# Tiles of a normalisation on two engines, q in halves, and other moves in a fused two-layer transformer kernel

## The chip, the cores and the metric

The kernel runs as one program on the 8 cores of a Trainium2 chip. Each core computes 128 rows of the output; no core waits for another. The time is the device time of the slowest core, in microseconds (us), for one launch.

## What is computed

The input x is 2 x 512 rows of 128 numbers. Two layers of three blocks are added to it in turn. The reference, cut to its frame:

```python
x = x + L0_attn(layernorm(x))            # linear recurrence over 512 rows, 16 heads of 8
x = x + L0_xattn(layernorm(x), ctx)      # 16 heads of 8, 77 context rows, softmax
x = x + L0_ffn(layernorm(x))             # 8 experts, the best two of a row by the router
x = x + L1_attn(layernorm(x))            # moving average, gates, laplace attention
x = x + L1_xattn(ctx, layernorm(x))      # 8 heads of 64, 589 keys
x = x + L1_ffn(layernorm(x))             # weights of three values, 8-bit rows

# L0_xattn, per head:   softmax((x Wq^T) k^T / sqrt(8)) v, then Wout
# L0_ffn, the router:   logits = x @ router_w^T ; softmax ; top 2 ; scores / their sum
```

## The kernel before, in words

The engines' programs are written out by hand in blocks (`tensor`, `vector`, `scalar`, `gpsimd`, `sync`); each engine does its instructions in the written order, and semaphores (`wait_ge`, `then_inc`) tie them together. Nothing reorders them. Every core keeps all of x, 8 tiles of 128 rows in `X` (batch 0: tiles 0 to 3, batch 1, which is its own: tiles 4 to 7), and computes both batches up to the second layer.

**Start.** TensorE runs filler products of a constant tile (`stream(bank, n)`, L784) until x lands. `variances` (L1283 to L1288) takes statistics, GpSimd raises to the power -0.5 (`rsqrt`, L369), VectorE makes the shift -mean*rstd (`shifts`, L1305), ScalarE writes the normalised tiles `Z` (`normal`, L493), TensorE turns them (`turn`, L794). VectorE scans them (`scans`, L1322), ScalarE squares the result (`squares`, L508); TensorE makes the block's output (`outputs`, L820) and the mean squares (`mean_squares`, L829); `add_scaled` (L1357) adds it to X.

**Ahead of the first cross attention.** For each batch: statistics of X (`variances(1, b)`), `rstd`, `shifts(1, b)`, four tiles of Z on ScalarE (`normal(1, b)`), turned by TensorE, copied (`x1_out`, L523), multiplied by Wq (`make_q`, L854), and split into a high and a low half-precision part (`high_q`, L528, ScalarE; `low_q`, L1366, VectorE), which signals `x_low`. GpSimd adds a bias row to X after each normalisation (`bias_x`, L430, 128 x 512 numbers), right behind `rstd(1, 1)` in its order for batch 0.

**First cross attention.** 16 units u of a tile and two pairs of strips give scores for the row maxima (`scores0`, L879; `max0`, L1383). Four halves h of two tiles: scores turned the other way (`products0`, L918), the maxima turned (`turn_neg`, L900) and subtracted (`less_max`, L931), the exponential (`exp0`, L551), the values and the sums (`values0`, L948), the division (`divide0`, two times `rd` L1403 and `oT` L1404), the output product (`out0`, L957), its addition to X (`add_out0`, L1459). The turned maxima of half 3 go to the bank that `out0(0)` wrote, so `turn_neg(3)` waits for `x_done` NB + 1, which `add_out0(0)` signals. `variances2`, `normal2`, `turn2` (L969), `high2` and `low2` (L1431), `copy2` (L564) prepare the experts' input for halves 0 and 1; for 2 and 3 it comes later, as one part.

**Experts.** 16 rounds n of `ups(n)` (L1005), `silu`, `hidden` and `downs(n)` (L1020). `router(b)` (L975) multiplies a full-precision copy of the input (`copy2` into `xT`) by the router's weights.

**Last attention.** 8 heads h: `scores1(h)` (L1210), `max1` (L1741), `exp1` (L745), `scale_p` (L1747), `turn_p` (L1217), `copy_p` and `copy_pc`, `values1` (L1228) into bank 6, `copy_o` (L1757), `out1` (L1233). Three pairs of banks hold scores.

Of the kernel before, what the change touches and what calls it, by code (L numbers as in the profile page):

```python
# [50 lines left out]
PASSES = ((0, 0), (0, 1), (1, 0))  # L51
PARTS2 = (slice(0, HP), slice(HP, SEQ), slice(SEQ, 2 * SEQ))
# [53 lines left out]
def program(nc, a, out):  # L106
    ctx = ExitStack()
    with ctx:
# [66 lines left out]
        uphl = sb("uphl", [P, 2, NE, 2 * FE], F16)  # L175
        qk0 = sb("qk0", [P, 3])
# [101 lines left out]
        up_high, up_low = sem("up_high"), sem("up_low")  # L278
        rot_ready = sem("rot_ready")
# [8 lines left out]
        z_ready, zT_ready, xT_ready = sem("z_ready"), sem("zT_ready"), sem("xT_ready")  # L288
        scan_done, sq_done = sem("scan_done"), sem("sq_done")
# [5 lines left out]
        x2_high, x2_low, xT2_copied = sem("x2_high"), sem("x2_low"), sem("xT2_copied")  # L295
# [29 lines left out]
        K_BANK, QK_BANK, V_BANK0, Y_BANK, MS_BANK, Q_BANK = 5, 6, ((3, 0), (4, 0)), (1, 0), 2, (6, 6)  # L325
# [32 lines left out]
        def _(pool):  # L358
# [67 lines left out]
            def bias_x(b):  # L426

                ts = slice(TB * b, TB * b + TB)
                pool.wait_ge(z_ready, NT + TB * (b + 1))
                pool.tensor_tensor(X[:, ts, :], X[:, ts, :], bias[:, BOUT:BOUT + D].rearrange("p (o d) -> p o d", o=1).to_broadcast([P, TB, D]),  # L430
                                   ALU.add).then_inc(bias_added, 1)
# [37 lines left out]
        def _(act):  # L469
# [40 lines left out]
            normal(0, 0)  # L510
            normal(0, 1)
# [6 lines left out]
            normal(1, 0)  # L518

            def x1_out(b):  # L520

                act.wait_ge(zT_ready, NT + TB * (b + 1))
                act.activation(xT[:, SEQ * b:SEQ * b + SEQ], B(Z_BANK[1][b]), ACT.Copy).then_inc(x1_copied, 1)  # L523

            def high_q(b):

                act.wait_ge(q_made, b + 1)
                act.activation(xhl[:, 0, SEQ * b:SEQ * b + SEQ], B(Q_BANK[b]), ACT.Copy, scale=X_UP).then_inc(x_high, 1)  # L528
# [5 lines left out]

            x1_out(0)
            high_q(0)
            normal(1, 1)

# [22 lines left out]
            def copy2(h):  # L561
                act.wait_ge(x2_low, h + 1)
                part = PARTS2[h]
                act.activation(xT[:, part], B(TURN2_BANK[h])[:, 0:part.stop - part.start], ACT.Copy).then_inc(xT2_copied, 1)  # L564

# [19 lines left out]
            x1_out(1)  # L585
            for h in range(HALF):
                copy_negT(h)
                if h == 0:
                    high_q(1)
                    expert_weights(0)  # L590
# [4 lines left out]
                if h == 3:  # L595
                    high2(0)
# [4 lines left out]
            copy2(0)  # L601
            high2(1)
            copy2(1)
# [46 lines left out]
            for n in range(2 * NE):  # L650
# [10 lines left out]
                if n == 6:  # L661
                    copy2(2)
# [110 lines left out]
        def _(pe):  # L773
# [13 lines left out]
            stream(4, 24)  # L787
# [44 lines left out]
            stream(4, 5)  # L832
# [14 lines left out]
            def make_q(b):  # L847

                pe.wait_ge(x1_copied, b + 1)
                if b == 0:  # L850
                    pe.wait_ge(qk_copied0, 1)
                if b == 1:
                    pe.wait_ge(x_low, 1)
                mm(B(Q_BANK[b]), early[:, E_Q:E_Q + D], xT[:, SEQ * b:SEQ * b + SEQ], start=True, stop=True).then_inc(q_made, 1)  # L854

            make_q(0)
            pe.wait_ge(x_done, 1)
            stream(1, 4)
            def score_waits(u):

                pe.wait_ge(x_low, u // (2 * TB) + 1)
                if u == 0:
                    pe.wait_ge(k_low, 1)
                    pe.wait_ge(v0_made, 2)
                if u == 1:
                    pe.wait_ge(ms_ready, 2)
                if 2 <= u < 5:
                    pe.wait_ge(s_used, u - 1)
                if u >= 5:
                    pe.wait_ge(s_used, u)  # L870

            def score_pass(u, p):
# [3 lines left out]
                at = 2 if u in (1, 3) else 4  # L876
# [12 lines left out]
            def turn_neg(h):  # L889

                pe.wait_ge(neg_ready, h + 1)
                if h == 0:
                    pe.wait_ge(identb_set, 1)
                    pe.wait_ge(x1_copied, 2)
                if h == 1:
                    pe.wait_ge(x_low, 2)
# [91 lines left out]
            def ups(n):  # L988
                b, e = n // NE, n % NE
                if n == 0:  # L990
                    pe.wait_ge(up_low, 4)
                    pe.wait_ge(xT2_copied, 1)
                if n == 1:
                    pe.wait_ge(xT2_copied, 2)
# [41 lines left out]
            stream(1, 3)  # L1036
            scores0(2)
            pe.wait_ge(x1_copied, 1)
            turn(1, range(TB, NT))
            scores0(3)  # L1040
            make_q(1)
# [6 lines left out]
            pe.wait_ge(x_low, 2)  # L1048
# [10 lines left out]
            for h in range(1, HALF):  # L1059
# [8 lines left out]
                if last:  # L1068
                    turn2(0)
# [10 lines left out]
                values0(h - 1, 2)  # L1080
            values0(HALF - 1, 0)
# [156 lines left out]
            scores1(1)  # L1238
# [634 lines left out]
```

## Time and profile before

| what | value |
|---|---|
| median of three runs | 173.63 us (173.4 to 185.03) |
| the profiled execution, its own time | 174.39 us |
| its span, slowest core (core 7) | 172.6 us |
| spans of the eight cores | 169.1 to 172.6 us |
| TensorE busy with products | 158.2 us, 92% of the span |
| VectorE busy | 129.2 us, 75% |
| ScalarE busy | 96.2 us, 56% |
| GpSimd busy | 29.1 us, 17% |

The profile's page is of core 7, the slowest. Its own time is 1.8 us more than the span of that core. PE is TensorE, PEld its weight loads, DVE VectorE, ACT ScalarE, POOL GpSimd. A full-precision product stands as two PE rows. L numbers are lines of the kernel before.

### The profile page before, as it was taken

To read this page: it belongs to the slowest core of one execution; us is meant where nothing else is said; L and a number is where in the kernel's file an instruction comes from. 1 tells how busy PE (TensorE), PEld (TensorE's weight loads), DVE (VectorE), ACT (ScalarE), POOL (GpSimd) and SP (SyncE) were. 2 spreads that over 40 slices of the span, in tenths; PEclk is the share of its full clock that TensorE was granted. 3 is DMA by queue.
4 is the path that set the end of the run, shared out by engine and by line. 5 is a ranking of instruction groups with operands and counts; after the bars stand their busy time and mean duration, and the time that the engine had idled before them with its cause. 6 is when DMAs were issued, how large, how long until landed. Compare 5 with 4: busy or idle time off the path is not lost.

```text
span 172.6 us, 3512 instructions; the slowest of 8 cores (169.1 to 172.6 us)
## 1 busy us (share of the span) xinstructions
PE 158.2 (92%) x1304; PEld 106.0 (61%) x1304; DVE 129.2 (75%) x370; ACT 96.2 (56%) x217; POOL 29.1 (17%) x72
## 2 busy tenths in 40 slices
PE   6979988999999989999899999989997599999982
PEld 2336833535556546777677776547964368899871
DVE  0288768678697778995999998779899957774660
ACT  2159155476762645399786979277663625656021
POOL 3073368760001010030002000500003000000110
PEclk9999999999999999999999999999999969999999
DMA  4619995000000000000000000000000000000000
GB/s 83 186 32 277 287 351 235 2 4 0 0 6 4 0 4 0 0 0 6 0 0 4 0 2 0 0 4 0 2 0 0 0 0 4 0 0 4 0 0 15
DMA packets 1832, 6.52 MB, mean 38 GB/s; under 512 B 331, under 2 KB 664, under 8 KB 1432
## 3 DMA queue, kind: packets, MB, share of 16 engines
q1 hardware_dynamic: 1528, 6.15, 11.3%
q10 hardware_dynamic: 288, 0.16, 0.4%
q8 instruction: 10, 0.16, 0.4%
q14 instruction: 6, 0.05, 0.1%
HBM read 6.24 MB, written 0.07 MB: 37 GB/s over the span
## 4 chain that ended last, share of the span: by engine, by line
PE 62%; DVE 19%; ACT 6%; DMA 4%; issue 4%; POOL 3%; DVEq 0%; ACTq 0%
PE banks L1005 12%; PE banks L1020 9%; PE banks L1228 6%; PE banks L948 4%; DMA X<-in_x 4%; PE banks L918 4%; PE banks L1210 3%; PE banks L1217 3%; PE banks L784 2%; POOL rs L369 2%; PE banks L879 2%; PE banks L1031 2%; PE banks L779 2%; DVE mx L1383 2%; PE banks L794 2%
## 5 line engine op out<-in xcount | busy, mean ns | idle before, releaser
L369 POOL TENSOR_TENSOR rs<-ve,half 128x2 f32<-128x2 f32 (+3 forms) x14 | 12.3, 879 | 127.9 <-DVE ve L1415 34.8
L784 PE MATMUL banks<-dense 128*128 128x512 bf16 (+1 forms) x93 | 25.4, 392 | 1.4 <-POOL dense L359 1.3
L1005 PE MATMUL banks<-xhl,uphl 128*128 128x512 f16 x96 | 23.3, 379 | 0.0
L633 ACT ACTIVATE turned<-banks,gate 128x128 f32<-128x128 f32 x60 | 17.3, 381 | 1.8 <-PE banks L1020 1.3
L1020 PEld LDWEIGHTS banks<-w_dn,hid 128*128 128x128 f32 x128 | 16.5, 191 | 2.8 <-issue 1.2
L1020 PE MATMUL banks<-w_dn,hid 128*128 128x128 f32 x128 | 17.1, 276 | 0.2 <-ACT turned L633 0.2
L1383 DVE TENSOR_REDUCE mx<-banks 128x8 f32<-128x616 f32 x16 | 12.7, 797 | 5.1 <-PE banks L879 4.9
L551 ACT ACTIVATE turned<-banks 103x1024 f32<-103x1024 f32 (+1 forms) x16 | 12.2, 810 | 7.0 <-PE banks L931 7.0
L784 PEld LDWEIGHTS banks<-dense 128*128 128x128 bf16 x93 | 9.3, 110 | 11.0 <-issue 4.2
L1005 PEld LDWEIGHTS banks<-xhl,uphl 128*128 128x128 f16 x96 | 9.3, 100 | 8.1 <-issue 0.4
L1500 DVE SCALAR_TENSOR_TENSOR hid<-banks,queries 128x512 f32<-128x512 f32 x16 | 11.0, 685 | 1.1 <-ACT queries L622 1.1
L622 ACT ACTIVATE queries<-banks 128x512 f32<-128x512 f32 x16 | 9.7, 609 | 3.2 <-PE banks L1005 3.1
L1508 DVE TENSOR_TENSOR X<-turned,X 128x512 f32<-128x512 f32 x15 | 10.3, 686 | 1.3 <-ACT turned L633 1.1
L745 ACT ACTIVATE w_up<-banks,mx 128x589 f32<-128x589 f32 x8 | 6.0, 753 | 9.3 <-DVE mx L1742 9.2
L918 PE MATMUL banks<-xhl,KS 32*103 32x256 f16 (+1 forms) x144 | 10.6, 276 | 0.5 <-DVE mx L1383 0.2
L1228 PE MATMUL banks<-late,kvX 128*128 128x128 f32 (+1 forms) x80 | 10.7, 280 | 0.3 <-DVE oT L1757 0.3
L493 ACT ACTIVATE Z<-X,shift,rs 128x128 f32<-128x128 f32 x16 | 6.6, 482 | 7.2 <-DVE shift L1305 7.2
L918 PEld LDWEIGHTS banks<-xhl,KS 32*103 32x103 f16 (+1 forms) x144 | 6.9, 121 | 5.7 <-ACT turned L551 3.2
L1228 PEld LDWEIGHTS banks<-late,kvX 128*128 128x128 f32 (+1 forms) x80 | 9.6, 191 | 1.0 <-issue 0.4
L1283 DVE BATCH_NORM_STATS2 st<-X 128x6 f32<-128x128 f32 x20 | 4.4, 281 | 7.7 <-DMA X<-in_x 7.6
L879 PE MATMUL banks<-KS,xhl 32*128 32x308 f16 x96 | 8.6, 291 | 0.9 <-DVE xhl L1366 0.6
L1210 PE MATMUL banks<-kvhl,qkhl 128*128 128x512 f16 (+1 forms) x48 | 8.1, 311 | 0.0
(271 smaller groups left out, 316.7 us busy)
## 6 DMA issues: line engine op xcount, KB each, us to landing
bias<-in_rows SPq DMA_DIRECT2D x1, 1152.0 KB, 12.7
w_up<-in_up SPq DMA_DIRECT2D x1, 1024.0 KB, 10.9
w_heads<-in_heads SPq DMA_DIRECT2D x1, 1024.0 KB, 15.4
w_mid<-in_mid SPq DMA_DIRECT2D x1, 676.0 KB, 7.7
X<-in_x SPq DMA_DIRECT2D x2, 256.0 KB, 7.0
w_dn<-in_down SPq DMA_DIRECT2D x1, 512.0 KB, 11.7
w_ffn<-in_ffn SPq DMA_DIRECT2D x1, 512.0 KB, 13.5
early<-in_early SPq DMA_DIRECT2D x1, 487.0 KB, 8.2
```

The costliest lines, as they stand in the source:

```text
L369: pool.tensor_tensor(o, i, half[0:o.shape[0], 0:o.shape[1]], ALU.pow).then_inc(done, 1)
L551: act.activation(pT0[0:rows, h % 2, c0:c0 + n, 2 * j:2 * j + 2, :].rearrange("p c j q -> p j c q"), banks[0:rows, 2 * j:2 * j + 2, 0:n * H ...
L633: ins = act.activation(weighted[:, n % 2, P * i:P * i + P], B(DOWN_BANK[n % 2])[:, P * i:P * i + P], ACT.Copy, scale=gate[:, t, e:e + 1])
L784: mm(B(o)[:, 0:width], dense[:, 0:P], dense[:, 0:width], start=True, stop=True)
L879: ins = mm(B(at + i)[:, 0:M_COLS], xhl[strip, x, P * t:P * t + P], KS[strip, m, t // TB, :], start=(p == 0), stop=(p == 2))
L918: mm(B(2 * j + i)[0:CH_ROWS[c], HP * k:HP * k + HP], KS[strip, m, h // 2, CH_AT[c]:CH_AT[c] + CH_ROWS[c]], xhl[strip, x, HP * h:HP * h + H ...
L1005: ins = mm(o, uphl[:, w, e, FE * s:FE * s + FE], xhl[:, x, SEQ * b:SEQ * b + SEQ], start=(p == 0), stop=(p == 2))
L1020: ins = mm(B(DOWN_BANK[n % 2])[:, P * i:P * i + P], hid[:, n % 2, P * i:P * i + P], w_dn[:, e, :], start=True, stop=True)
L1210: ins = mm(pair[h % 3][:, k0:k1], qkhl[:, x, h, :], kvhl[:, m, k0:k1], start=(p == 0), stop=(p == 2))
L1228: ins = mm(o, kvX[0:rows, c, :], pT1[0:rows, h % 2, c, :], start=(c == 0), stop=(c == TB))
L1383: dve.tensor_reduce(mx0[:, t // 2 % 2, t % 2, 2 * HPS * j:2 * HPS * (j + 1)].rearrange("p (s h) -> p s h", s=2), banks[:, at:at + 2, 0:M_C ...
L1500: dve.scalar_tensor_tensor(hid[:, n % 2, :], B(VAL_BANK[n % 3]), UP_BACK, sg[:, n % 2, :], ALU.mult, ALU.mult).then_inc(hid_ready, 1)
```

## The change

Seven things change.

1. **Start.** The first filler run has 16 products and not 24, the second 2 and not 5, and 5 are put ahead of the first mean squares. `mean_squares(b)` goes ahead of `outputs(b)`. VectorE makes `shifts(0, 1)` ahead of the small products for q k; ScalarE copies q k behind `normal(0, 0)`.
2. **Tiles on two engines.** Of batch 0, VectorE normalises tiles 0 and 1 (behind both `value_slots`), ScalarE tiles 2 and 3.
3. **q in halves.** Tiles 0 and 1, tiles 2 and 3 go through copy, product and split as two parts of 256 columns, batch 1 as one of 512. On VectorE both low parts stand ahead of `variances(1, 1)`, which stood ahead of `low_q(0)`.
4. **Banks of the first score units.** u = 0 and 2 use banks 2 and 3, all others 4 and 5.
5. **End of the first cross attention.** VectorE does `divide0(1, 0)` and `divide0(1, 1)` ahead of `add_out0(0)`, and both `normal2` and `low2` behind `add_out0(1)`; `turn2(0)` goes behind `values0(2, 2)`.
6. **Router.** It multiplies the two half-precision parts in three passes (12 products of 8 columns for a batch and not 4 in full precision); `copy2` goes.
7. **Last attention.** `scores1(2)` stands ahead of `turn_p(0)`, `scale_p(1)` ahead of `copy_pc(0)`; the last head's values go to bank 4 and don't wait for `o1_copied`.

VectorE ahead of the first maxima, before (V: value slots; shift: the normalisation's shift; X: `add_scaled`; xhl: low part of q; mx: maxima):

```order
L1347 TENSOR_TENSOR V<-banks,con 103x128 x3
L1305 SCALAR_TENSOR_TENSOR shift<-mv,rs 128x4
L1357 SCALAR_TENSOR_TENSOR X<-banks,sq,X 128x128 x4
L1283 BN_STATS st<-X 128x6 x4
L1286 BN_AGGR mv<-st 128x2 x4
L1288 TENSOR_SCALAR ve<-mv 128x4
L1347 TENSOR_TENSOR V<-banks,con 103x128 x3
L1366 SCALAR_TENSOR_TENSOR xhl<-banks,xhl 128x512
L1305 SCALAR_TENSOR_TENSOR shift<-mv,rs 128x4
L1383 TENSOR_REDUCE mx<-banks 128x8 x4
```

and now:

```order
L1370 TENSOR_TENSOR V<-banks,con 103x128 x6
L1328 SCALAR_TENSOR_TENSOR shift<-mv,rs 128x4
L1400 TENSOR_SCALAR Z<-X,mv,rs 128x128 x2
L1381 SCALAR_TENSOR_TENSOR X<-banks,sq,X 128x128 x4
L1390 SCALAR_TENSOR_TENSOR xhl<-banks,xhl 128x256 x2
L1306 BN_STATS st<-X 128x6 x4
L1309 BN_AGGR mv<-st 128x2 x4
L1311 TENSOR_SCALAR ve<-mv 128x4
L1328 SCALAR_TENSOR_TENSOR shift<-mv,rs 128x4
L1411 TENSOR_REDUCE mx<-banks 128x8 x4
```

The low parts of q, now two, stand ahead of the statistics of batch 1, and two tiles Z are normalised here.

VectorE at the end of the first cross attention, behind the last negated maxima (rd and oT: a division; X 128x256: `add_out0`), before:

```order
L1395 TENSOR_SCALAR neg<-mx 128x8x4
L1396 SCALAR_TENSOR_TENSOR neg<-mx,neg 128x8x4
L1459 TENSOR_TENSOR X<-banks,X 128x256
L1410 BN_STATS st<-X 128x6 x2
L1413 BN_AGGR mv<-st 128x2 x2
L1415 TENSOR_SCALAR ve<-mv 128x2
L1403 RECIPROCAL rd<-banks 128x128
L1404 TENSOR_TENSOR oT<-banks,rd 128x128
L1425 TENSOR_SCALAR Z<-X,mv,rs 128x128 x2
L1403 RECIPROCAL rd<-banks 128x128
L1404 TENSOR_TENSOR oT<-banks,rd 128x128
L1431 SCALAR_TENSOR_TENSOR xhl<-banks,xhl 128x256
```

and now:

```order
L1424 SCALAR_TENSOR_TENSOR neg<-mx,neg 128x8x4
L1574 SCALAR_TENSOR_TENSOR rthl<-w_mid,rthl 128x8
L1431 RECIPROCAL rd<-banks 128x128
L1432 TENSOR_TENSOR oT<-banks,rd 128x128
L1431 RECIPROCAL rd<-banks 128x128
L1432 TENSOR_TENSOR oT<-banks,rd 128x128
L1487 TENSOR_TENSOR X<-banks,X 128x256
L1438 BN_STATS st<-X 128x6 x2
L1441 BN_AGGR mv<-st 128x2 x2
L1443 TENSOR_SCALAR ve<-mv 128x2
L1487 TENSOR_TENSOR X<-banks,X 128x256
L1438 BN_STATS st<-X 128x6 x2
```

The first `add_out0` stood ahead of the two divisions of half 1 and now stands behind them.

TensorE at the start of the last attention, behind the scores of heads 0 and 1 (con,w_up: a head's probabilities turned), before:

```order
L1217 MATMUL banks<-con,w_up 128x128 x4
L1218 MATMUL banks<-con,w_up 77x128
L1210 MATMUL banks<-kvhl,qkhl 128x512
L1210 MATMUL banks<-kvhl,qkhl 128x77
L1210 MATMUL banks<-kvhl,qkhl 128x512
L1210 MATMUL banks<-kvhl,qkhl 128x77
L1210 MATMUL banks<-kvhl,qkhl 128x512
L1210 MATMUL banks<-kvhl,qkhl 128x77
L1217 MATMUL banks<-con,w_up 128x128 x4
L1218 MATMUL banks<-con,w_up 77x128
```

and now, from the scores of head 2:

```order
L1232 MATMUL banks<-kvhl,qkhl 128x512
L1232 MATMUL banks<-kvhl,qkhl 128x77
L1232 MATMUL banks<-kvhl,qkhl 128x512
L1232 MATMUL banks<-kvhl,qkhl 128x77
L1232 MATMUL banks<-kvhl,qkhl 128x512
L1232 MATMUL banks<-kvhl,qkhl 128x77
L1239 MATMUL banks<-con,w_up 128x128 x4
L1240 MATMUL banks<-con,w_up 77x128
L1239 MATMUL banks<-con,w_up 128x128 x4
L1240 MATMUL banks<-con,w_up 77x128
```

The six score products of head 2 stood between the turns of heads 0 and 1 and now stand ahead of both.

The diff, cut:

```diff
             act.activation(decay[:, :], decay[:, :], ACT.Copy, scale=lam[:, :]).then_inc(decay_set, 1)
-            act.wait_ge(l_con, 16)
-            act.wait_ge(qk_summed, 1)
-            act.activation(qk0[:, 1:2], B(QK_BANK)[:, 0:1], ACT.Copy).then_inc(qk_copied0, 1)
...
             normal(0, 0)
+            act.wait_ge(l_con, 16)
+            act.wait_ge(qk_summed, 1)
+            act.activation(qk0[:, 1:2], B(QK_BANK)[:, 0:1], ACT.Copy).then_inc(qk_copied0, 1)
...
-            normal(1, 0)
+            act.wait_ge(norm_shift, NB + 1)
+            for t in (2, 3):
+                act.activation(Z[:, t, :], X[:, t, :], ACT.Identity, scale=rs[:, t:t + 1], bias=shift0[:, t:t + 1]).then_inc(z_ready, 2)
...
             x1_out(0)
+            x1_out(1)
             high_q(0)
+            high_q(1)
             normal(1, 1)
...
-            stream(4, 24)
+            stream(4, 16)
...
+            stream(4, 5)
+            mean_squares(0)
             outputs(0)
-            mean_squares(0)
             value_rows(0)
+            mean_squares(1)
             outputs(1)
-            mean_squares(1)
             value_rows(1)
-            stream(6, 11)
-            turn(1, range(TB), 6)
-            stream(6, 2)
+            stream(6, 10)
...
+            turn_first(0)
+            turn_first(1)
+            stream(6, 1)
             make_q(0)
-            pe.wait_ge(x_done, 1)
-            stream(1, 4)
+            make_q(1)
+            pe.wait_ge(k_spread, 1)
+            stream(5, 2)
...
                 if h == 3:
                     pe.wait_ge(x_done, NB + 1)
...
             def router(b):
-                pe.wait_ge(xT2_copied, b + 2)
+                pe.wait_ge(x2_low, b + 2)
+                if b == 0:
+                    pe.wait_ge(rt_low, 1)
                 for t in range(TB * b, TB * b + TB):
-                    ins = mm(B(LG_BANK[b])[:, NE * (t % TB):NE * (t % TB) + NE], xT[:, P * t:P * t + P], w_mid[:, M_RT:M_RT + NE], start=True, stop=True)
+                    for p, (x, w) in enumerate(PASSES):
+                        ins = mm(B(LG_BANK[b])[:, NE * (t % TB):NE * (t % TB) + NE], xhl[:, x, P * t:P * t + P], rthl[:, w, :],
+                                 start=(p == 0), stop=(p == 2))
...
                 if last:
-                    turn2(0)
                     values0(h - 1, 1)
                     out0(h - 2)
...
                 values0(h - 1, 2)
+            turn2(0)
             values0(HALF - 1, 0)
             turn2(1)
...
-                if h >= 1:
+                if 1 <= h < H1 - 1:
                     pe.wait_ge(o1_copied, h)
-                o = B(6)[:, 0:P]
+                o = B(4 if h == H1 - 1 else 6)[:, 0:P]
...
             scores1(1)
+            scores1(2)
             pe.wait_ge(qk_low, 4)
...
             add_scaled(0)
             variances(1, 0, 1.0, EPS)
             ms(1)
             value_slots(0)
+            value_slots(1)
             shifts(1, 0)
+            for t in range(2):
+                dve.tensor_scalar(Z[:, t, :], X[:, t, :], mv[:, t, 0:1], rs[:, t:t + 1], ALU.subtract, ALU.mult).then_inc(z1_first, 1)
             add_scaled(1)
+            low_q(0)
+            low_q(1)
             variances(1, 1, 1.0, EPS)
-            value_slots(1)
-            low_q(0)
             shifts(1, 1)
...
+            divide0(1, 0)
+            divide0(1, 1)
             add_out0(0)
             variances2(0)
-            divide0(1, 0)
-            normal2(0)
-            divide0(1, 1)
-            low2(0)
             add_out0(1)
             variances2(1)
+            normal2(0)
             normal2(1)
+            low2(0)
+            low2(1)
             divide0(2, 0)
-            low2(1)
             divide0(2, 1)
...
             scale_p(0)
+            scale_p(1)
             for h in range(H1):
                 copy_pc(h)
-                if h + 1 < H1:
+                if 2 <= h + 1 < H1:
                     scale_p(h + 1)
```

## Rows read from the trace of the kernel before

**Rows 1.** the cores: span and granted TensorE clock of five of the eight

```profile
core 0: 170.8 us, clock 0.999
core 3: 172.4 us, clock 0.990
core 5: 172.4 us, clock 0.990
core 6: 169.1 us, clock 1.000
core 7: 172.6 us, clock 0.990
```

**Rows 2.** core 7 in order of time (start, length, engine, line, operation, idle before and its releaser)

```profile
7.55 0.87 DVE L1283 BATCH_NORM_STATS2 st<-X 128x6 f32<-128x128 f32 x4 [7.55 <-DMA X<-in_x]
```

**Rows 3.** core 6 in order of time: its first work on x, and q k

```profile
4.42 0.87 DVE L1283 BATCH_NORM_STATS2 st<-X 128x6 f32<-128x128 f32 x4 [4.42 <-DMA X<-in_x]
8.82 0.17 ACT L487 ACTIVATE qk<-banks 128x1 f32<-128x1 f32 x1 [2.00 <-PE banks L803]
```

**Rows 4.** core 7 in order of time, first normalisation ahead of the q product, 22 to 30

```profile
22.29 0.16 DVE L1305 SCALAR_TENSOR_TENSOR shift<-mv,rs 128x4 f32<-128x4 f32 x1 [0.46 <-POOL rs L369]
24.43 0.87 DVE L1283 BATCH_NORM_STATS2 st<-X 128x6 f32<-128x128 f32 x4
26.00 1.01 POOL L369 TENSOR_TENSOR rs<-ve,half 128x4 f32<-128x4 f32 x1 [1.45 <-DVE ve L1288]
26.98 1.26 POOL L430 TENSOR_TENSOR X<-X,bias 128x512 f32<-128x512 f32 x1
27.61 0.65 DVE L1305 SCALAR_TENSOR_TENSOR shift<-mv,rs 128x4 f32<-128x4 f32 x1
28.29 1.65 ACT L493 ACTIVATE Z<-X,shift,rs 128x128 f32<-128x128 f32 x4 [1.33 <-DVE shift L1305]
28.36 2.35 DVE L1383 TENSOR_REDUCE mx<-banks 128x8 f32<-128x616 f32 x3
```

**Rows 5.** groups by shape: L854 q product (busy, mean ns), L1431 low part of 256 columns

```profile
L854 PE MATMUL banks<-queries,early 128*128 128x512 f32 x4 | 2.2, 644 | 0.4 <-ACT queries L523 0.4
L1431 DVE SCALAR_TENSOR_TENSOR xhl<-banks,xhl 128x256 f16<-128x256 f32 x2 | 0.8, 420 | 0.5 <-ACT xhl L559 0.5
```

**Rows 6.** core 7 in order of time, the last quarter of the first attention, 53 to 57

```profile
53.69 0.61 PE L948 MATMUL banks<-turned,summer 102*32 102x256 f32 x8
53.80 0.42 DVE L1459 TENSOR_TENSOR X<-banks,X 128x256 f32<-128x256 f32 x1
54.23 0.86 PE L918 MATMUL banks<-xhl,KS 32*103 32x256 f16 x12
55.02 0.28 PE L900 MATMUL banks<-identb,neg 128*128 128x128 bf16 x2
55.13 0.96 DVE L1403 RECIPROCAL rd<-banks 128x128 f32<-128x128 f32 x1
56.12 0.29 DVE L1404 TENSOR_TENSOR oT<-banks,rd 128x128 f32<-128x128 f32 x1
```

**Rows 7.** core 7 in order of time: the second router

```profile
83.10 1.06 PE L975 MATMUL banks<-w_mid,queries 128*128 128x8 f32 x8 [0.51 <-ACT queries L564]
```

**Rows 8.** core 7 in order of time, the last attention: heads 0, 2 and the last values

```profile
138.31 0.88 PE L1217 MATMUL banks<-con,w_up 128*128 128x128 f32 x4 [2.02 <-DVE w_up L1747]
143.81 0.60 PE L1217 MATMUL banks<-con,w_up 128*128 128x128 f32 x4
158.88 1.35 PE L1228 MATMUL banks<-late,kvX 128*128 128x128 f32 x10 [0.25 <-DVE oT L1757]
```

**Rows 9.** core 6 in order of time: the same two heads

```profile
136.07 0.63 PE L1217 MATMUL banks<-con,w_up 128*128 128x128 f32 x4 [2.02 <-DVE w_up L1747]
140.37 0.61 PE L1217 MATMUL banks<-con,w_up 128*128 128x128 f32 x4
```

**Rows 10.** core 7: busy us (count) of PE, PEld, DVE, ACT, POOL; granted clock; DMA

```profile
138.00:142.00 4.00, 3.69 (x17) 2.69 (x18) 1.97 (x6) 0.96 (x4) 0.00 (x0) 0.57 0.00 0
```

More of the change, by code:

```diff
@@ L517, in _, with x1_out, high_q @@
             act.activation(emat[:, 0:2, :], ema[:, 0:2, :], ACT.Tanh, scale=0.5).then_inc(small_sig, 1)
-            normal(1, 0)
[L520 to L528, printed above, removed]
+            act.wait_ge(norm_shift, NB + 1)
+            for t in (2, 3):
+                act.activation(Z[:, t, :], X[:, t, :], ACT.Identity, scale=rs[:, t:t + 1], bias=shift0[:, t:t + 1]).then_inc(z_ready, 2)
+            def x1_out(n):
+                part = PARTS1[n]
+                act.wait_ge(zT_ready, NT + part.stop // P)
+                act.activation(xT[:, part], B(X1_BANK[n])[:, 0:part.stop - part.start], ACT.Copy).then_inc(x1_copied, 1)
+            def high_q(n):
+                part = PARTS1[n]
+                act.wait_ge(q_made, n + 1)
+                act.activation(xhl[:, 0, part], B(Q_BANK[n])[:, 0:part.stop - part.start], ACT.Copy, scale=X_UP).then_inc(x_high, 1)
             def turn(b):
@@ new lines, in turn_first, with make_q @@
+            def turn_first(n):
+                if n == 1:
+                    pe.wait_ge(v0_made, 1)
+                for i in range(2):
+                    t = 2 * n + i
+                    if n == 0:
+                        pe.wait_ge(z1_first, t + 1)
+                    else:
+                        pe.wait_ge(z_ready, NT + 2 * i + 2)
+                    tr(B(X1_BANK[n])[:, P * i:P * i + P], Z[:, t, :], ident).then_inc(zT_ready, 1)
+            def make_q(n):
+                part = PARTS1[n]
+                pe.wait_ge(x1_copied, n + 1)
+                if n == 0:
@@ L851, in make_q @@
                     pe.wait_ge(qk_copied0, 1)
-                if b == 1:
+                if n == 1:
+                    pe.wait_ge(x_done, 1)
+                if n == 2:
                     pe.wait_ge(x_low, 1)
-                mm(B(Q_BANK[b]), early[:, E_Q:E_Q + D], xT[:, SEQ * b:SEQ * b + SEQ], start=True, stop=True).then_inc(q_made, 1)
+                mm(B(Q_BANK[n])[:, 0:part.stop - part.start], early[:, E_Q:E_Q + D], xT[:, part], start=True, stop=True).then_inc(q_made, 1)
+            turn_first(0)
@@ L875, in score_pass @@
                 x, m = PASSES[p]
-                at = 2 if u in (1, 3) else 4
+                at = 2 if u in (0, 2) else 4
                 for i in range(2):
@@ L1035, in _ @@
             scores0(1)
-            stream(1, 3)
+            pe.wait_ge(x_done, 2)
+            stream(0, 3)
             scores0(2)
-            pe.wait_ge(x1_copied, 1)
             turn(1, range(TB, NT))
             scores0(3)
-            make_q(1)
+            make_q(2)
             products0(0, 0, (0, 1), 4)
@@ L1318, in _ @@
             dve.tensor_tensor_scan(reach[:, :], decay[:, :], zero[:, :].to_broadcast([P, SEQ]), 1.0, ALU.mult, ALU.add).then_inc(reach_set, 1)
+            shifts(0, 1)
             def scans(b):
@@ L1331, in _ @@
             dve.tensor_scalar(Wo0[:, :], early[:, E_OW:E_OW + D], col("nw"), qk0[:, 1:2], ALU.mult, ALU.mult).then_inc(wo_ready, 1)
-            shifts(0, 1)
             scans(0)
@@ L1361, in _, with low_q @@
             ms(0)
-            def low_q(b):
-                part = slice(SEQ * b, SEQ * b + SEQ)
-                dve.wait_ge(x_high, b + 1)
-                dve.scalar_tensor_tensor(xhl[:, 1, part], B(Q_BANK[b]), X_UP, xhl[:, 0, part], ALU.mult, ALU.subtract).then_inc(x_low, 1)
+            def low_q(n):
+                part = PARTS1[n]
+                dve.wait_ge(x_high, n + 1)
+                dve.scalar_tensor_tensor(xhl[:, 1, part], B(Q_BANK[n])[:, 0:part.stop - part.start], X_UP, xhl[:, 0, part],
+                                         ALU.mult, ALU.subtract).then_inc(x_low, 1)
             add_scaled(0)
@@ L1380, in max0 @@
                 t, j = u // 2, 1 - u % 2
-                at = 2 if u in (1, 3) else 4
+                at = 2 if u in (0, 2) else 4
                 dve.wait_ge(s_ready, u + 1)
@@ L1467, in read_logits @@
                 dve.wait_ge(lg_ready, b + 1)
[L1468 removed]
+                dve.tensor_scalar(lg[:, ts, :], B(LG_BANK[b])[:, 0:TB * NE].rearrange("p (t e) -> p t e", e=NE), UP_BACK, None,
+                                  ALU.mult).then_inc(lg_read, 1)
             def choose(b):
@@ L1756, in copy_o @@
                 dve.wait_ge(pv_ready, h + 1)
-                dve.tensor_copy(oT1[:, h % 2, :], B(6)[:, 0:P]).then_inc(o1_copied, 1)
+                dve.tensor_copy(oT1[:, h % 2, :], B(4 if h == H1 - 1 else 6)[:, 0:P]).then_inc(o1_copied, 1)
             max1(0)
```

62 lines of the change are left out of this document (29 added, 33 removed).

## The prediction

> **What bounds the kernel now.** I read the cores first. Spans differ by 3.5 us [rows 1], and most of that is the moment at which x is there: core 7 begins its statistics at 7.55 us, core 6 at 4.42 [rows 2, 3]. The time is that of the slowest core, so each part of the change has to be judged on a core where x comes late. Then the table of busy time: TensorE is busy 92% of core 7's span and VectorE 75%, and the chain of waits runs mostly over TensorE. A move is therefore worth what it takes out of TensorE's few gaps, and costs what new gap it makes. Last I looked at the granted clock: cores 3, 5 and 7 have 0.990 on average, core 0, whose x is late too, 0.999 [rows 1]. On core 7 the loss is one piece, 0.57 over 138 to 142 us [rows 10]; of the two levels (1.2 and 2.4 GHz) that is mostly the lower. It comes right behind a gap of 2.02 us of TensorE [rows 8].
>
> The sum is made against the profiled execution, 174.39 us, and then carried to the median of 173.63 by the ratio, which shifts a sum of this size by less than 0.01 us.
>
> **Start of the program.** On core 7 VectorE goes from statistics to shift to scan without a free place, and the filler products end before x is used. Fewer of them, and the copy of q k behind the first normalisation, then move nothing: 0. The scans begin later by what now stands between shift and scan (two small operations), but ScalarE's square of them was waiting for ScalarE itself, so the mean squares come when they did. Cost 0, with 0.3 us against me if that cover is thinner. Putting the mean squares ahead of the outputs swaps one gap for filler: TensorE can't start the mean squares before the square is done, which is as late as before, and the outputs follow while GpSimd takes its power. 0.
>
> **The first normalisation and q in halves.** Before, the shift of batch 0 is made at 22.29 [rows 4], and q's low part ends at 27.6, where `shifts(1, 1)` starts. Now: value slots of both batches first, shift at about 22.5; tiles on two engines, the last at 23.6 and not 24.1; then copies of half the width; two products of half the 1.1 us that one of 512 columns takes (2.2 us for two products), and two low parts of 0.42 each [rows 5], the second of which runs while nothing else does. I get the second low part done at 26.0, so the first scores can start 1.6 us earlier. That is the gain that the words of the change point to, and I think it is lost again, one step further. VectorE's order decides it. Before, the statistics of batch 1 were taken from 24.43 on, in the time in which q was made; GpSimd began the power 1.57 us later, at 26.00 [rows 4]. Now VectorE waits for both low parts first and begins these statistics at 26.0. The power begins at 27.6 and ends at 28.6, when the shift is wanted.
>
> There a second thing comes in. The shift of batch 1 takes 0.65 us in the trace, the one of batch 0 0.16, for the same four columns, and it ends at 28.26, when GpSimd's addition of the bias row, 26.98 plus 1.26, ends too [rows 4]. So that addition holds the shift up. It stands right behind the power in GpSimd's order and began 0.03 us before the power's modelled end, so in the changed kernel, where VectorE has nothing else to do until the power is done, I expect it to be first again: 28.55 to 29.8, and the shift behind it. The Trainium skill (SBUF — State Buffer, "SBUF: two separate sides") says that VectorE with two SBUF inputs and GpSimd take one pair of ports as an exclusive lock, and that whichever starts first keeps it for its whole instruction. By that rule the trace agrees at 27.61, but it would also have held up the shift at 22.29, which ran inside another GpSimd power of 1 us and took 0.16.
>
> Behind the shift are queued ScalarE's four tiles of batch 1 (28.29) and, on VectorE, the first maxima (28.36) [rows 4]. Both come at 29.85: 1.5 us later. TensorE has its scores early but can't go on: units 2 and 3 need the banks that the maxima free, and `make_q(2)` needs the tiles. So **+1.5 us**. Bounds: without the hold-up the shift is done at 28.75, +0.5; with both low parts 0.3 later than I reckon, +1.8. I take +1.5, since the row of the same pair of operations shows the hold-up.
>
> The move of banks for units 0 to 3 makes unit 4 wait for unit 3's maxima, for which the products beside it wait too: 0.
>
> **End of the first cross attention.** Here the order of VectorE puts two divisions ahead of `add_out0(0)`. The divisions need the last values of half 1, whose products end at 54.3 (53.69 plus 0.61). TensorE issues the next twelve products at 54.23 and then turns the maxima of half 3 at 55.02 [rows 6], and that turn waits for `add_out0(0)`, which was done at 54.22. Now: 54.4 for the start of the first division, 0.96 and 0.29 us for each with the small steps between, 1.2 us from one to the next (55.13 to the end of `oT` at 56.41 is 1.28), so 56.8 to 56.9; then the addition of 0.42 [rows 6] to 57.25. TensorE turns the maxima at 57.3 and not at 55.02: a gap of 2.2 us in an engine that had none there. Everything of half 3 follows it. The second place where TensorE waited in this stage, for `normal2(1)`, stays about as long, as both `normal2` now come behind `add_out0(1)`: +0.1. VectorE gets to the experts' rounds with more behind it, its divisions of halves 2 and 3 being moved behind both `low2`; I give 0.2. **+2.5 us**, bounds 1.9 (the chain of divisions at its shortest, and TensorE's later gap swallowed) and 2.9.
>
> **Router.** The second router waits 0.51 us for the full-precision copy [rows 7]; the half-precision parts it now reads are there before. -0.5. Its own products: 8 rows of full precision took 1.06 us; now 12 of 8 columns with a weight load each, at half precision. The two bounds are half as long and as long for a load, which makes -0.3 to +0.5 for both routers; I take 0. **-0.5 us.**
>
> **Last attention.** TensorE waits 2.02 us for the first head's scaled probabilities [rows 8, 9]. The scores of head 2 now lie in that gap. What this gives is read two heads later. Core 6, whose clock stays up, has 4.30 us between the turn of head 0 and of head 2 (136.07, 140.37) [rows 9]. Of that, VectorE's chain (maxima, exponential, scaling) and not TensorE becomes the limit, and in it the maxima of head 2 come earlier only by the scaling of head 1 that moved ahead of the copy, 0.5 us. -0.5, bounds -0.9 and 0. The last head's values need no longer wait for the copy of the head before: TensorE had 0.25 to 0.45 us there [rows 8], **-0.4**. Together -0.9.
>
> The clock: core 7 has 5.50 us between the same two turns (138.31, 143.81), core 6 4.30 [rows 8, 9]. The lower clock costs 1.2 us. With the scores of head 2 in it the gap of 2.02 us is 1.25 us of idle time. None of the other gaps of that size is followed by the lower clock in this trace, so I take it back: -1.2. The Trainium skill (TensorE: Matmul & The Clock Gate, "Part 1: The HAM clock gate") has the clock fall to half when the array was idle; by it the new gap at 55 us is a danger of the same kind, which is the second rival.
>
> **Sum.** 0 + 1.5 + 2.5 - 0.5 - 0.9 - 1.2 = +1.4 us on 174.39: 175.8, which is 175.0 from the median of 173.63. That is under 1% slower, no change by the measure of 2% (about what a measurement of this kernel can tell from none).
>
> **Rivals.**
> 1. *The new gap costs the clock.* 2.2 us of idle TensorE at 55 is as long as the gap that was followed by the lower clock on three cores. For it: three of four late cores fell behind 2.02 us. Against: core 0 and the early ones didn't. Price 1.2, as at 138: 176.2; where the work behind it is denser, 1.7: 176.7. Chance 0.24.
> 2. *Slower by more than 2%.* Same mechanism at the start as well: with 8 filler products fewer, TensorE has nothing to do for 2 us before the q k product on a late core; at the lower clock the mean squares (1.05 us) and the turns ahead of them take up to twice as long, +1. It decides if the lower clock still holds when the mean squares start. With rival 1, 177.3 and more. Chance 0.09.
> 3. *No hold-up of the shift* (VectorE gets there first and takes 0.16 us). +0.5 for +1.5: 174.0. For it: the shift at 22.29 was not held up. Chance 0.16.
> 4. *Not slower: the late cores are early.* If in the timed runs no core gets x late, the fillers matter: on core 6 the q k copy at 8.82 waited 2.00 us for TensorE [rows 3], and the normalisation behind it for the copy. With 16 fillers up to 1.3 us are gained: 173.7, and 172.8 with rival 3. Chance 0.12.
> 5. *The change doesn't do what it says*: tiles on two engines end at 23.6 but TensorE's filler and values end later and eat it. Then the low parts come 0.3 later: 175.3, inside the forecast.
> 6. *Faster by over 2%*: a stage that I hold to be bound isn't. I see no row for it: 0.04.
>
> **Numbers.** Forecast 0.35. Slower by over 2% begins at 177.1: rival 2 and a small part of rival 1, 0.13. Faster by over 2%: 0.04. Within: 0.83. The range reaches from rivals 3 and 4 together, 172.9, to rival 1 with the upper bounds, 177.3.
>
> **What the changed profile would show.** TensorE's first scores near 26 us on core 7, with the first maxima nonetheless behind 29; the shift of batch 1 again longer than 0.5 us and ending with GpSimd's addition; a gap of some 2.2 us ahead of the turn of half 3, released by `add_out0`; no wait of the second router; the wait ahead of head 0's turn near 1.3 us and no clock of 0.5 behind it. The prediction is wrong if the divisions don't hold `add_out0(0)` up, or if the gap at 55 is made up for by the experts' rounds.

## The result, and the profile after

The changed kernel takes **184.8 us** (median of 5 runs, 182.76 to 185.67) against 173.63 for the kernel before, with a ratio of **1.0525** (interval 1.0499 to 1.055). Ratios, here and below, compare the fast executions alone, for the changed kernel those of 182.56 and 182.76 us, while a median is of all runs. I had predicted 175.0, and 177.3 as the upper end. In every execution of the changed kernel each of the eight cores shows a mean granted clock of 0.907 to 0.98, on both halves of the chip: the lower clock belongs to this kernel.

The profiled execution took 183.25 us, 181.5 of it on core 5. The cores answer to [rows 1]:

```profile
core 3: 172.7 us, clock 0.980
core 5: 181.5 us, clock 0.915
core 6: 181.0 us, clock 0.915
core 7: 177.8 us, clock 0.952
```

Core 5 had x early (4.36 us) and is still the slowest; core 3 had it at 3.76 and is the fastest. So the cores now differ by their clock and not by when x comes. The page of core 5 shows where, in 40 slices of 4.54 us:

```profile
PE   7899939999999598979999999998999779999982
PEclk9999985555599957999999999999999999999999
```

The lower level (5 is 1.2 of 2.4 GHz) stands in the slices from 27 to 50 us and again from 63 to 68. The slices from 72 us on are 9. Core 5 in order of time around the start of the first piece, which answers to [rows 4]:

```profile
22.74 0.68 PE L900 MATMUL banks<-KS,xhl 32*128 32x308 f16 x12
22.95 0.86 DVE L1306 BATCH_NORM_STATS2 st<-X 128x6 f32<-128x128 f32 x4
24.52 1.01 POOL L374 TENSOR_TENSOR rs<-ve,half 128x4 f32<-128x4 f32 x1 [3.07 <-DVE ve L1311]
25.49 1.26 POOL L437 TENSOR_TENSOR X<-X,bias 128x512 f32<-128x512 f32 x1
25.55 1.22 DVE L1328 SCALAR_TENSOR_TENSOR shift<-mv,rs 128x4 f32<-128x4 f32 x1 [1.12 <-POOL rs L374]
26.69 1.49 DVE L1411 TENSOR_REDUCE mx<-banks 128x8 f32<-128x616 f32 x2
26.80 1.65 ACT L496 ACTIVATE Z<-X,shift,rs 128x128 f32<-128x128 f32 x4 [4.22 <-DVE shift L1328]
27.63 0.95 PE L900 MATMUL banks<-KS,xhl 32*128 32x308 f16 x6 [3.45 <-DVE mx L1411]
```

Read it from the top. The scores of the first units are done early; the statistics of batch 1 start only then, behind the low parts; the power follows them; the bias addition starts ahead of the shift and the shift lasts until it ends (1.22 us, where batch 0's takes 0.15); the maxima come behind the shift. TensorE, which needs the banks of unit 0 for unit 2, is idle for 3.45 us. That last number is one that I hadn't worked out. What it does is in the granted clock by stretch on core 5:

```profile
26.00:38.00 12.00, 10.37 (x72) 5.13 (x72) 6.45 (x10) 5.66 (x10) 7.79 (x28) 0.50 0.01 1
38.00:50.00 12.00, 12.00 (x106) 6.10 (x104) 5.90 (x12) 4.80 (x7) 0.58 (x1) 0.51 0.01 1
```

The columns are as in [rows 10]; the last but two is the granted clock, and the number in brackets behind TensorE's busy time its rows. TensorE is recorded as busy for all 12 us of the second stretch, and gets through 106 rows. The second gap answers to [rows 6]:

```profile
60.74 0.96 DVE L1431 RECIPROCAL rd<-banks 128x128 f32<-128x128 f32 x1 [0.41 <-PE banks L969]
63.13 0.41 DVE L1487 TENSOR_TENSOR X<-banks,X 128x256 f32<-128x256 f32 x1
63.69 0.37 PE L921 MATMUL banks<-identb,neg 128*128 128x128 bf16 x2 [2.23 <-DVE X L1487]
65.87 1.08 PE L969 MATMUL banks<-turned,V 103*32 103x256 f32 x8
```

Behind 2.23 us of idle time eight value products last 1.08 us and not 0.64. All eight cores show a lower clock here: 0.70 to 0.90 over 55 to 72 us. The rows that answer to [rows 7, 8]:

```profile
77.51 0.45 PE L999 MATMUL banks<-rthl,xhl 128*128 128x8 f16 x12
80.80 1.47 PE L1027 MATMUL banks<-xhl,uphl 128*128 128x512 f16 x6 [1.08 <-DVE lg L1496]
94.81 0.45 PE L999 MATMUL banks<-rthl,xhl 128*128 128x8 f16 x12
149.50 0.63 PE L1239 MATMUL banks<-con,w_up 128*128 128x128 f32 x4 [1.26 <-DVE w_up L1778]
153.12 0.66 PE L1239 MATMUL banks<-con,w_up 128*128 128x128 f32 x4
```

The routers take 0.45 us each and the second waits for nothing; a new wait of 1.08 us stands behind the first. The last attention starts behind a gap of 1.26 and keeps its clock.

To put sizes on it I measure from one event to the next: x to the first maxima, to the turn of half 3, to the first experts' product, to the turn of head 0, to the last operation. Each number is the difference of two starts in the traces of all eight cores.

| stretch, us | before, core 7 | after, cores 1, 2, 7 (x late) | after, core 5 |
|---|---|---|---|
| x to first maxima | 20.81 | 22.25 to 22.50 | 22.33 |
| maxima to turn of half 3 | 26.66 | 30.35 to 32.34 | 37.00 |
| that turn to the first experts' product | 9.55 | 12.57 to 13.30 | 12.52 |
| experts, to the turn of head 0 | 73.74 | 73.25 to 73.28 | 73.29 |
| last attention to the end | 31.93 | 29.61 | 29.61 |

Core 5 loses 13 us in the second and third stretch. The others move by 2.3 us or less.

### The profile page after: what moved, and what is told of

Same layout as the page of the kernel before. It is cut to its first block, busy times and chain, and to the rows that moved or that the text cites. A ratio compares the mean times of both kernels' runs of the same rounds, so it can differ in the third digit from the quotient of the medians.

```text
span 181.5 us, 3515 instructions; the slowest of 8 cores (172.7 to 181.5 us)
## 1 busy us (share of the span) xinstructions
PE 163.8 (90%) x1301; PEld 108.2 (60%) x1301; DVE 129.9 (72%) x374; ACT 94.7 (52%) x215; POOL 29.2 (16%) x72
## 4 chain that ended last, share of the span: by engine, by line
PE 40%; DVE 10%; issue 2%; ACT 2%; POOL 0%; DVEq 0%
PE banks L1027 10%; PE banks L1042 8%; PE banks L1250 5%; PE banks L1239 2%; PE banks L1232 2%; PE banks L1053 2%; PE banks L782 2%; PE banks L1135 1%; DVE queries L1710 1%; PE banks L1149 1%; PE banks L1255 1%; PE banks L1153 1%; PE banks L787 1%; DVE qkhl L1743 1%; DVE keys L1677 1%
## 5 line engine op out<-in xcount | busy, mean ns | idle before, releaser
L787 PE MATMUL banks<-dense 128*128 128x512 bf16 (+1 forms) x80 | 24.3, 422 | 1.3 <-POOL dense L364 1.3
L900 PE MATMUL banks<-KS,xhl 32*128 32x308 f16 x96 | 11.8, 372 | 3.6 <-DVE mx L1411 3.5
L939 PE MATMUL banks<-xhl,KS 32*103 32x256 f16 (+1 forms) x144 | 14.7, 350 | 0.4 <-DVE mx L1411 0.2
L939 PEld LDWEIGHTS banks<-xhl,KS 32*103 32x103 f16 (+1 forms) x144 | 9.6, 159 | 8.3 <-ACT turned L563 4.6
L787 PEld LDWEIGHTS banks<-dense 128*128 128x128 bf16 x80 | 8.0, 111 | 9.9 <-issue 4.3
L969 PE MATMUL banks<-turned,V 103*32 103x256 f32 (+1 forms) x96 | 9.0, 451 | 0.0
L969 PE MATMUL banks<-turned,summer 103*32 103x256 f32 (+1 forms) x96 | 8.8, 443 | 0.0
L900 PEld LDWEIGHTS banks<-KS,xhl 32*128 32x128 f16 x96 | 4.1, 105 | 6.4 <-issue 5.3
```

The costliest lines, as they stand in the source:

```text
L787: mm(B(o)[:, 0:width], dense[:, 0:P], dense[:, 0:width], start=True, stop=True)
L900: ins = mm(B(at + i)[:, 0:M_COLS], xhl[strip, x, P * t:P * t + P], KS[strip, m, t // TB, :], start=(p == 0), stop=(p == 2))
L939: mm(B(2 * j + i)[0:CH_ROWS[c], HP * k:HP * k + HP], KS[strip, m, h // 2, CH_AT[c]:CH_AT[c] + CH_ROWS[c]], xhl[strip, x, HP * h:HP * h + H ...
L969: ins = mm(B(HALF_BANK[h % 2])[STRIP * j:STRIP * j + STRIP, at0:at0 + HP], lhs, pT0[0:rows, h % 2, c, j, :], start=(c == 0 and at0 == 0), ...
```

## The experiments

**Theory.** The waits have the sizes that I gave them, and the rest is the clock: the two gaps that the waits open in TensorE (3.45 and 2.23 us) lower it. **Rival.** The new order itself is slower by that much (banks, contention, longer chains), and the clock only comes with it.

### Filling both gaps

```diff
             pe.wait_ge(x_done, 2)
-            stream(0, 3)
+            stream(0, 18)
             scores0(2)
...
+                if last:
+                    pe.wait_ge(s_used, 2 * NT)
+                    stream(5, 10)
                 turn_neg(h)
```

The filler products write banks that aren't in use. The changed kernel's orders and waits stay; one wait is added, ahead of the second run of fillers, for maxima that TensorE's work there didn't have to wait for (the row at 52.98 below shows no idle time).

> The changed kernel with filler products in TensorE's two new gaps and nothing else changed: 15 more ahead of the scores of unit 2, 10 ahead of the turn of half 3. Every wait and every other order stays. Theory C (the clock): the gaps themselves cost about 4 us, and the rest of the 11 us is TensorE at the lower clock behind them; with the gaps filled the granted clock stays at 1.00 and the time falls from 183-185 to 175-178. Rival W (the waits alone, each pushing the work behind it): filler gives nothing, 183-185. Both expect the first maxima and the turn of half 3 released by the same VectorE instructions as in the changed kernel.

Measured: 176.49 us (6 runs, the three fastest 174.93 to 175.39). The kernel before had a median of 178.47 in that series, with a spread of 172.31 to 180.02, so it gives no ratio. A second series is `a_fill_2`, the same kernel:

> The changed kernel with both gaps filled, once more, for a ratio against the kernel before. From the terms without the clock (a first stage 2.0 us later, 2.3 for the divisions, less 0.5 for the router and 2.3 for the last attention with its clock): +1.5 us, ratio 1.005-1.012.

Measured: **174.93 us** (9 runs, 174.15 to 175.25), ratio **1.0075** (1.0048 to 1.0102). In the profile of `a_fill` every core has a clock of 0.987 or more. Core 1 of it in order of time, TensorE only:

```profile
22.91 4.06 PE L787 MATMUL banks<-dense 128*128 128x512 bf16 x18
27.18 0.57 PE L900 MATMUL banks<-KS,xhl 32*128 32x308 f16 x6 [0.21 <-DVE mx L1414]
...
52.98 2.33 PE L787 MATMUL banks<-dense 128*128 128x512 bf16 x10
55.27 0.27 PE L921 MATMUL banks<-identb,neg 128*128 128x128 bf16 x2
```

and core 7 of it over the stretch in which core 5 of the changed kernel ran at 0.51:

```profile
38.00:50.00 12.00, 11.87 (x192) 6.87 (x192) 9.55 (x19) 7.62 (x15) 1.25 (x3) 1.00 0.01 3
```

The shift is still held for 1.22 us and the first maxima are as late, but 192 rows and not 106 pass in the same 12 us. Twenty-five more products that compute nothing take 10 us off the kernel's median, and 7.7 us by the executions that the ratios use. The rival falls: with the same orders and the same waits the change costs 0.75%, which is what I had predicted for it without the clock.

### One gap alone

`a_fill1` has the first edit of the two.

> The changed kernel with filler in the first gap alone (15 products more ahead of the scores of unit 2), the second gap left. Theory C: the clock stays up until the gap ahead of the turn of half 3 and is lower behind it for 5 to 8 us: 2 to 3.5 us more than with both gaps filled, 178-180. Rival: if the second gap only lowers the clock where the first has already done so, the same as with both filled.

Measured: 177.15 us (4 runs), a little below the expected 178 to 180, ratio 1.0211 (1.0183 to 1.0239). So the clock behind the first gap costs 3.1%, or 5.5 us, by the ratios, and 7.6 us by the medians (184.8 less 177.15); behind the second it costs 2.2 to 2.4. In this profile the clock behind the second gap stayed at 1.00 on core 5 alone, and there the stretch to the first experts' product takes 9.49 us; on the other seven it takes 11.03 to 12.51. Core 5, then core 0, from shortly ahead of the turn:

```profile
58.00:68.00 10.00, 9.24 (x144) 5.14 (x145) 5.44 (x21) 5.66 (x9) 1.46 (x2) 1.00 0.01 2
```

```profile
55.00:68.00 13.00, 12.25 (x144) 6.59 (x145) 5.44 (x21) 5.66 (x9) 1.46 (x2) 0.74 0.01 1
```

The same 144 rows of TensorE and the same work on VectorE, in 10 us and in 13. The same gap did this on one core and not on the other.

### Taking apart the first gap

Three kernels each put one part back as it was: the statistics ahead of the low parts; the bias addition behind the shift, by a wait; the order at the end of the cross attention.

```diff
+            variances(1, 1, 1.0, EPS)
             low_q(0)
             low_q(1)
-            variances(1, 1, 1.0, EPS)
             shifts(1, 1)
```

> The changed kernel with VectorE's statistics of batch 1 ahead of both low parts of q again; the rest as changed, the hold-up of the shift by GpSimd's addition too. The first maxima come about 1.5 us earlier and the gap ahead of unit 2's scores falls from 3.4 to about 1.5 us. Theory C: no lower clock behind it, so several us more than the 1.5 are gained: 177-180. Rival W: 1.5 us, 181.5-183.5.

```diff
                     pool.wait_ge(z1_first, 2)
+                    pool.wait_ge(norm_shift, 2 * NB)
```

> The changed kernel with GpSimd's addition of the bias row to batch 0 waiting until the shift of batch 1 is made. The shift takes 0.16 us and not 1.22, the gap ahead of unit 2's scores falls from 3.4 to 2.4 us. Both theories: 1.1 us less. Theory C adds that the lower clock follows the gap on fewer cores, or for a shorter time, since core by core it lasted 3.5 to 24 us behind 3.4 us of idle: 179-183. Rival W: 182-183.5. If GpSimd's addition isn't what holds the shift up, it stays at 1.2 us.

```diff
-            divide0(1, 0)
-            divide0(1, 1)
             add_out0(0)
             variances2(0)
+            divide0(1, 0)
+            normal2(0)
+            divide0(1, 1)
+            low2(0)
             add_out0(1)
```

> The changed kernel with the old order at the end of the first cross attention (VectorE's add_out0(0) ahead of the divisions of half 1, turn2(0) and high2(0) where they were); the rest as changed. Theory C: the gap of 2.2 us and the lower clock behind it go, 2.3 us and some 3 us: 178-180. Rival W: only the 2.3 us: 181-182.5.

Measured: 182.34, 182.23 and 180.05 us (5, 4 and 4 runs), in the series of `a_fill`, so again without a ratio, and the second spreads from 177.16 to 183.95. The first misses what the theory gave it, 177 to 180 with no lower clock behind the gap that is left; its time lies where the rival, the waits alone, has it. The second fits both, the third is at the upper end of the theory's 178 to 180. What separates them is in the rows and not in these times. The resumption of TensorE on core 3 of the first two, then core 1 of the third:

```profile
27.39 0.57 PE L900 MATMUL banks<-KS,xhl 32*128 32x308 f16 x6 [1.37 <-DVE mx L1411]
```

```profile
25.08 0.16 DVE L1329 SCALAR_TENSOR_TENSOR shift<-mv,rs 128x4 f32<-128x4 f32 x1 [1.12 <-POOL rs L374]
25.41 1.26 POOL L438 TENSOR_TENSOR X<-X,bias 128x512 f32<-128x512 f32 x1 [0.37 <-DVE shift L1329]
26.10 0.57 PE L901 MATMUL banks<-KS,xhl 32*128 32x308 f16 x6 [2.40 <-DVE mx L1412]
```

```profile
31.16 0.95 PE L901 MATMUL banks<-KS,xhl 32*128 32x308 f16 x6 [3.45 <-DVE mx L1412]
```

The gap of 3.45 us is made of two parts: the order of the statistics is worth 2.1 of it (1.37 left), the bias addition 1.06 (2.40 left), which is also what the shift loses (1.22 to 0.16). Each repair alone leaves a gap, and the granted clock still fell behind it: behind 1.37 us on five of eight cores of the first (0.76 over 26 to 40 us on core 3), behind 2.40 us on all eight of the second. So the theory's step that a gap of 1.4 us is harmless is what failed in `a_stats`, and neither repair alone brings the clock back.

### The end of the cross attention alone

`b_end` is the kernel before with only this order of the change (the inverse of the third edit, with the turns and copies that go with it); `b_end_fill` has ten filler products in its gap.

> The kernel before with the change's order at the end of the first cross attention alone (divisions of half 1 ahead of add_out0(0), normal2 and low2 behind add_out0(1), turn2(0) and high2(0) later). Theory C: a gap of 2.2 us ahead of the turn of half 3 on every core, the lower clock behind it, 2.3 + 2 to 4 us more than before: ratio 1.025-1.035. Rival W: 2.3 to 2.5 us, 1.014.

> The kernel before with the change's order at the end of the first cross attention, as run before (ratio 1.035), and ten filler products in TensorE's gap ahead of the turn of half 3. The gap's work stays as late as it was. Theory C: only the 2.2 to 2.3 us of the gap are left, ratio 1.012-1.015. Rival: the divisions cost later rounds too, ratio over 1.02.

Measured: 179.75 us, ratio 1.0347 (1.0328 to 1.0366), and 176.7, ratio 1.0185 (1.0138 to 1.0231). This order costs 1.85% by its waits and 1.6% more by the clock behind them. The second is a little above what I had expected, 1.012 to 1.015. Core 1 of `b_end_fill` shows why in the experts:

```profile
70.88 1.47 PE L1004 MATMUL banks<-xhl,uphl 128*128 128x512 f16 x6 [0.58 <-DVE lg L1470]
```

VectorE is behind by its moved divisions and reads the router's logits later, so TensorE waits ahead of the third `ups`; the experts' stretch is 74.46 us and not 73.74.

### The last attention alone

`b_last` is the kernel before with part 7 of the change.

> The kernel before with the change's part in the last attention alone: scores of head 2 ahead of the first turn, scaling of head 1 ahead of the copy, the last values in bank 4. Expected from the terms: 0.5 and 0.4 us, and no lower clock behind the gap ahead of the first turn, which cost the slowest core 1.2 us: 1 to 2 us less than before, ratio 0.988-0.994. Rival: the lower clock comes behind the gap of 1.3 us as it did behind 2.0, ratio 0.995.

Measured: 171.38 us (4 runs), ratio **0.9863** (0.9845 to 0.9881), -2.4 us, slightly more than expected. Core 7, against [rows 8, 9]:

```profile
136.73 0.63 PE L1217 MATMUL banks<-con,w_up 128*128 128x128 f32 x4 [1.26 <-DVE w_up L1748]
140.35 0.66 PE L1217 MATMUL banks<-con,w_up 128*128 128x128 f32 x4
```

3.62 us from head 0 to head 2, where before had 4.30 with full clock and 5.50 without.

### The version that the runs point to

`a_all` is the changed kernel with all three repairs: statistics, bias addition, end of the cross attention.

> The changed kernel with three things put right: statistics of batch 1 ahead of the low parts of q, GpSimd's addition of the bias row behind the shift, and the old order at the end of the first cross attention. Kept are the tiles on two engines, q in halves, the banks, the router, the last attention and the fillers of the start. Theory C (the changes that I priced at a gain were gains, and the two gaps with the clock behind them were the whole loss): no gap over 1 us ahead of the turn of half 3, granted clock 1.00, the second router's wait and 1.1 us of the last attention gone: 3 to 4 us less than before, ratio 0.975-0.985. Rival M (the moves at the start cost something of their own, tiles on two engines or q in halves): no better than before, ratio 0.99-1.01.

Measured: **168.93 us** (5 runs), ratio **0.9716** (0.9698 to 0.9734), a little better than the expected 0.975: faster than the kernel before by 4.7 us and than the changed one by 14 us (15.9 by the medians). Every core is at 0.99 or more. Core 7:

```profile
26.46 0.16 DVE L1330 SCALAR_TENSOR_TENSOR shift<-mv,rs 128x4 f32<-128x4 f32 x1 [0.46 <-POOL rs L374]
26.80 1.26 POOL L438 TENSOR_TENSOR X<-X,bias 128x512 f32<-128x512 f32 x1 [0.37 <-DVE shift L1330]
```

`a_nohold` is the same without the wait of the bias addition.

> The best version so far (ratio 0.972) with GpSimd's addition of the bias row right behind the power again, as in the changed kernel: the shift of batch 1 held up for 1.06 us. The gap ahead of unit 2's scores is 1.4 us. If no lower clock follows, 1.1 us more, ratio 0.978; behind that gap it followed on two of four cores looked at before, which would make it 0.985-1.0.

Measured: 175.01 us (12 runs, 172.04 to 188.75), ratio 0.9941 (0.9887 to 0.9994), which rests on the two fastest, 172.04 and 172.57 us. A hold-up of 1.06 us costs 3.9 us by the ratios and 6 by the medians, since it leaves a gap. TensorE on core 7, and the stretch behind:

```profile
28.12 0.90 PE L901 MATMUL banks<-KS,xhl 32*128 32x308 f16 x6 [1.37 <-DVE mx L1412]
```

```profile
27.00:38.00 11.00, 9.46 (x74) 4.76 (x74) 6.04 (x11) 5.49 (x10) 7.29 (x28) 0.69 0.02 9
```

From the first maxima to the turn of half 3 this kernel takes 26.72 us on core 2, as `a_all` does on all its cores, and 28.12 to 30.07 on the seven others.

## Why the prediction was wrong

**The order of the waits was right.** The late cores have their first scores 18.3 to 18.6 us behind x (before 20.20; I had said 1.6 earlier). The maxima nonetheless come 1.45 to 2.0 us later, counted from x, over the late cores of the changed kernel and of the filled one (predicted 1.5), for both reasons given: the statistics behind the low parts, and the shift held by GpSimd's addition, which `a_hold` and `a_all` show by removing it.

**The step that failed is the +1.5 of the first normalisation.** It priced the later maxima and ended there. It had both halves of the gap in hand, scores 1.6 us earlier and maxima 1.5 later, and never put them together: TensorE stands between them, idle for 3.45 us. In the start I had swapped filler for work with a cost of 0, and in rival 2 looked for a lower clock only ahead of the q k product. The price behind this gap is 1.3 to 8.1 us by core (the second stretch of the changed kernel on its eight cores, less the 29.0 of the filled one), 5.5 us by the ratios and 7.6 by the medians. The forecast had it at nothing.

**Rival 1 was underrated.** The 2.23 us gap at the turn of half 3 was predicted to the tenth (2.2). I gave it 0.24 to cost the clock, since three of eight cores had fallen behind 2.02 us in the trace before. It did on all eight cores of this profile. Its price was given as 1.2 to 1.7 us; the third stretch lost 1.55 to 3.8 against 9.49, because the clock stays low for longer than one piece of 2 us.

**The experts were right in sum by luck, from two wrong terms.** Predicted: +0.2 for a VectorE that is behind, -0.5 for the router, its own products 0. In `a_all`, whose VectorE isn't behind, the experts take 72.22 us against 73.74: -1.5, as each router's products are 0.45 and not 1.06 us (I had taken 0 between -0.3 and +0.5, both too dear). In the filled kernel they take 73.27: +1.05 for the new wait for `lg`, and not +0.2. Together -0.45; I had -0.3.

**Last attention and clock: right.** -0.9 and -1.2 predicted; from the turn of head 0 to the end it is 29.61 us against 30.74 (core 6, full clock) and 31.93 (core 7), so -1.1 and -1.2. The wait ahead of head 0's turn is 1.26, where I had said near 1.3.

**Start: 0, nothing in these runs speaks against it** on a late core. It wasn't tried alone.

The filled kernel adds up on a core with x late: +1.45 to 2.0, +2.3, +1.05, -1.5, -2.3, which is +1.0 to +1.55 us; measured 0.75% or 1.3 us. The forecast of +1.4 was the time of a kernel whose gaps cost no clock.

For the first gap the Trainium skill (TensorE: Matmul & The Clock Gate, "Part 1: The HAM clock gate") says that the array, once it has stood idle, is granted half its clock until it has been busy again for a while. The fall agrees, behind 3.45 us here; the return does not on core 5, which stayed at 0.50 to 0.51 while busy (last section). The same page ("Why this matters for your kernels") advises against long idle gaps between bursts of products. Here short ones matter too: the clock fell behind 2.23 us on all eight cores and behind the 1.37 us of `a_nohold` on seven of eight. On the hold-up, the Trainium skill (SBUF — State Buffer, "SBUF: two separate sides") has a VectorE instruction with two SBUF inputs and a GpSimd instruction that reads SBUF exclude each other, the one that starts first for its whole length: at the bias addition the trace agrees (1.22 us against 0.16).

## What to carry to other kernels

Where a change lets an engine's work start earlier and what releases it later, add the two: the gap between them is a term of its own, and on TensorE it can cost more than its length (the clock behind 3.45 us of gap took 5.5 to 7.6 us). Before a change of order is dropped, try filler products in the gap, or find the one instruction that makes it: here two orders and one wait, put right, turn 5% slower into 3% faster. And judge the parts one by one; this change held -2.4 us (last attention) and -1.5 (router) under some +13.

## What the runs showed that I had not expected

**How long the clock stays low differs by core behind the same gap.** Behind 3.45 us, core 5 of the changed kernel ran at 0.50 to 0.51 for some 24 us while TensorE was recorded as busy for 22.4 of them; core 3 had a mean of 0.95 over 22 to 55 us, a loss of 1.3 us. The work there is products of strips of 32 rows. What decides it is open: I had no run that changes only the shape of that work.

**A third level of the clock.** In the profile of `a_stats` cores 0, 1, 4 and 5 stand at 0.81, between the two levels, from 122 or 130 us to the end, and their last attention takes 33.76 us and not 29.61. Cores 4 and 5 enter it first, cores 0 and 1 some 8 us later, none behind a gap that the other four don't have. No run here shows why.

**Short gaps can do it.** Lower clock behind 2.02 us on three of eight cores (before, and again `b_end_fill`) but on all eight in `b_end`, behind 1.37 us on seven of eight (`a_nohold`) and five of eight (`a_stats`), behind 2.23 us on eight of eight (changed) and on seven of eight in `a_fill1` and in `b_end`. A gap of 1.26 us at the last attention was followed by none in `b_last`. Length alone doesn't sort these.

**GpSimd and VectorE don't always exclude each other.** Core 7 of the kernel before, beside the shift at 22.29 [rows 4]:

```profile
22.23 1.01 POOL L369 TENSOR_TENSOR sq<-sq,half 128x4 f32<-128x4 f32 x1
```

The shift of batch 0 ran in 0.16 us beside a GpSimd power of 1.01 us over 4 columns; the addition of 128 x 512 held the same instruction for 1.22 us. The length of a GpSimd row is rough, so how far the two overlapped is not exact.
